# FFN with a Hadamard transform on eight cores: the hand-over from the up-projection to the second transform and the down-projection

**Trace summary.** One profiled execution on the slowest core, in us unless ns is written; L12 is line 12 of the kernel. 1 busy time (PEld: TensorE's weight loads), 2 busy tenths in 40 slices (PEclk: granted clock), 3 DMA queues, 4 the chain that ended last, 5 costly groups with the idle time before them and its releaser, 6 DMA issues.

```text
span 2042.5 us, 23410 instructions; the slowest of 8 cores (2037.0 to 2042.5 us)
## 1 busy us (share of the span) xinstructions
PE 1950.6 (95%) x9187; PEld 897.3 (44%) x9368; DVE 364.8 (18%) x523; ACT 395.9 (19%) x555; POOL 137.2 (7%) x249
## 2 busy tenths in 40 slices
PE   3779999999999999999999999999996999999999
PEld 2434444444444444444444444444442344444444
DVE  7961705000442010000010000010000000000000
ACT  5863021111112111111111111111113720000000
POOL 4000000000000000000000000000001000010100
PEclk9779999999999999999999999999997999999999
DMA  9920008462833987777878778787779067391840
GB/s 146 158 40 1 1 1 137 80 125 51 185 125 77 97 99 89 93 95 88 101 87 96 91 91 99 86 100 89 93 96 136 1 115 132 70 170 50 143 105 21
DMA packets 69865, 186.71 MB, mean 91 GB/s; under 512 B 7680, under 2 KB 24064, under 8 KB 67200
## 3 DMA queue, kind: packets, MB, share of 16 engines
q0 software_dynamic: 47568, 134.76, 44.0%
q1 hardware_dynamic: 17584, 42.05, 17.0%
q10 hardware_dynamic: 4608, 8.39, 1.3%
HBM read 286.36 MB, written 16.78 MB: 148 GB/s over the span
## 4 chain that ended last, share of the span: by engine, by line
PE 91%; DMA 4%; DVE 3%; issue 1%; POOL 0%; ACT 0%; DVEq 0%; SPq 0%; ACTq 0%; POOLq 0%
PE pp L728 22%; PE pp L693 22%; PE pp L684 22%; PE pp L609 8%; PE pp L662 5%; PE pp L638 5%; PE pp L599 3%; DVE bn L396 2%; DMA arena<-xT 2%; PE pp L673 1%; PE pp L704 1%; DMA arena<-arena 1%; DMA arena<-wvH 1%; PE pp L552 1%; DVE mx L413 1%
## 5 line engine op out<-in xcount | busy, mean ns | idle before, releaser
L684 PE MATMUL pp<-arena 128*128 128x512 bf16 x2007 | 459.9, 379 | 2.2
L693 PE MATMUL pp<-arena 128*128 128x512 bf16 x2007 | 459.9, 379 | 2.2
L728 PE MATMUL pp<-arena 128*128 128x512 bf16 x2007 | 450.6, 379 | 3.4 <-ACT arena L378 1.0
L728 PEld LDWEIGHTS pp<-arena 128*128 128x128 bf16 x2048 | 196.2, 98 | 252.5 <-issue 26.0
L693 PEld LDWEIGHTS pp<-arena 128*128 128x128 bf16 x2048 | 200.4, 98 | 241.6
L684 PEld LDWEIGHTS pp<-arena 128*128 128x128 bf16 x2048 | 200.3, 98 | 241.4
L492 DVE TENSOR_TENSOR arena<-arena,pp 128x512 bf16<-128x512 bf16 x128 | 88.1, 688 | 820.8 <-PE pp L693 808.0
L360 ACT ACTIVATE arena<-pp 128x512 bf16<-128x512 f32 x128 | 76.4, 597 | 764.1 <-PE pp L684 745.6
L609 PE MATMUL pp<-arena 128*128 128x512 bf16 x751 | 166.6, 379 | 1.0 <-issue 0.2
L609 PEld LDWEIGHTS pp<-arena 128*128 128x128 bf16 x768 | 74.5, 98 | 91.7 <-issue 3.4
L638 PE MATMUL pp<-arena 128*128 128x512 bf16 x502 | 110.3, 379 | 1.9 <-DMA arena<-wvH 1.4
(11 more groups left out here) (57 smaller groups left out, 752.2 us busy)
## 6 DMA issues: line engine op xcount, KB each, us to landing
arena<-w1H POOLq DMA_DIRECT2D x64, 512.0 KB, 5.6
arena<-w3H POOLq DMA_DIRECT2D x64, 512.0 KB, 5.5
arena<-w2H POOLq DMA_DIRECT2D x64, 512.0 KB, 6.6
arena<-xT POOLq DMA_DIRECT2D x32, 512.0 KB, 52.2
arena<-arena SPq DMA_DIRECT2D x128, 128.0 KB, 9.6
arena<-wvH POOLq DMA_DIRECT2D x16, 512.0 KB, 5.3
arena<-woH POOLq DMA_DIRECT2D x4, 2048.0 KB, 25.0
arena<-xT SPq DMA_DIRECT2D x8, 1024.0 KB, 6.0
```

The lines of the kernel that those rows point to most:

```text
L684: mm = e.matmul(bank[u % 2], w1_sb[a % 4][:, c, :], y2[:, c, tt * 512:(tt + 1) * 512], start=(c == 0), stop=(c == 15))
L693: mm = e.matmul(bank[2 + u % 2], w3_sb[a % 4][:, c, :], y2[:, c, tt * 512:(tt + 1) * 512], start=(c == 0), stop=(c == 15))
L728: mm = e.matmul(bank[4 * (p % 2) + tc], hp[:, b, (4 * tg + tc) * 128:(4 * tg + tc + 1) * 128], w2_sb[q % 16][:, b % 4, :], start=(b == 0), ...
```

**Starting point.**

- median of 3 runs: 2044.1 us (2043.31 to 2045.1)
- the profiled execution, its own time: 2044.07 us
- its span in the profile, slowest core: 2042.5 us (cores 2037.0 to 2042.5)
- TensorE (PE) busy: 1950.6 us, 95%
- TensorE on the chain that ended last: 91% (DMA 4%, VectorE 3%, issue 1%)
- VectorE / ScalarE / GpSimd busy: 18% / 19% / 7%
- mean granted TensorE clock by core: 0.98

**Computes.**

```python
x = x + attn(layernorm(x), Wq, Wk, Wv, Wo)          # (2, 4096, 2048)
# ffn, with W1, W3 (8192, 2048) and W2 (2048, 8192)
y = layernorm(x)
hidden = silu(y @ W1.T) * (y @ W3.T)                # 8192 features per token
hidden = fwht(hidden) / sqrt(8192)                  # Walsh-Hadamard over the features
x = x + hidden @ W2.T
```

**Patch.** Three things are moved. (1) The buffers of Wv blocks 2 and 3 are new ones in another part of the arena, and they are loaded earlier. (2) The last four chunks are computed first for token half 0 and then for token half 1, and each half is scattered by itself. (3) The second transform uses 64x64 quarters of the array: a step `t` covers one token half of two slices by four matmuls, each on its own quarter and into one half of the partitions of one of two banks; a burst is two steps. ScalarE evicts one bank of a step and VectorE the other. The order of features inside `hp` after the transform changes by this, and the rows of W2 are permuted on the host to match. Bursts 0 to 15 hold token half 0, and 16 to 31 half 1; they stand between groups of the first two passes of the down-projection, which waits for the half that it uses.

```diff
-UNITS = [(0, 0), (1, 0), (0, 1), (1, 1)] + [(a, tt) for a in range(2, NA) for tt in range(2)]
+TAIL = NA - 4
+UNITS = ([(0, 0), (1, 0), (0, 1), (1, 1)]
+         + [(a, tt) for a in range(2, TAIL) for tt in range(2)]
+         + [(a, tt) for tt in range(2) for a in range(TAIL, NA)])
...
+        wv_early = [carve(R0 + 88 * KB, BF16, 16, 128), carve(R0 + 92 * KB, BF16, 16, 128)]
...
+        def had_bank(u):
+            return 2 if u == 127 else 4 + u % 2
+
+        def burst_base(i):
+            return 4 if i < 18 else 0
...
-            e.wait_ge(s_ay, 32)
+            e.wait_ge(s_ay, 28)
             load_wv(2)
             load_wv(3)
             for i in range(4, 16):
+                if i == 6:
+                    e.wait_ge(s_ay, 32)
                 e.wait_ge(s_v, i - 3)
                 load_wv(i)
...
-            for a in range(NA):
+            for a in range(TAIL):
                 e.wait_ge(s_h1e, UNIT_OF[a, 1] + 1)
                 for s in range(2):
                     e.dma_start(out=hp[s * 64 + a:s * 64 + a + 1, :, :],
                                 in_=h1s[a % 2][s * 64:(s + 1) * 64, :]).then_inc(s_sc[a % 2], 16)
...
+            for tt in range(2):
+                for a in range(TAIL, NA):
+                    cols = slice(tt * 512, (tt + 1) * 512)
+                    e.wait_ge(s_h1e, UNIT_OF[a, tt] + 1)
+                    for s in range(2):
+                        e.dma_start(out=hp[s * 64 + a:s * 64 + a + 1, :, cols],
+                                    in_=h1s[a % 2][s * 64:(s + 1) * 64, cols]
+                                    ).then_inc(s_sct[2 * tt + a % 2], 16)
...
             def h1_evict(u):
                 a, tt = UNITS[u]
                 e.wait_ge(s_h, u + 1)
-                if a >= 2 and tt == 0:
+                if 2 <= a < TAIL + 2 and tt == 0:
                     e.wait_ge(s_sc[a % 2], 32 * (a // 2))
-                e.copy(h1s[a % 2][:, tt * 512:(tt + 1) * 512], bank[4 + u % 2]).then_inc(s_h1e, 1)
+                if a >= TAIL + 2:
+                    e.wait_ge(s_sct[2 * tt + a % 2], 32)
+                e.copy(h1s[a % 2][:, tt * 512:(tt + 1) * 512], bank[had_bank(u)]).then_inc(s_h1e, 1)
...
-            for b in range(64):
-                e.wait_ge(s_h64, b + 1)
-                e.activation(hp[:, b, :], pair[2 + b % 2][:, :], AF.Copy,
-                             scale=FWHT_SCALE).then_inc(s_h2e, 1)
+            def h2_evict(i):          # ScalarE; VectorE has the same for bank + 1 and slice 2k + 1
+                for j in range(2):
+                    t = 2 * i + j
+                    cols = slice((i // 16) * 512, (i // 16) * 512 + 512)
+                    k = t % 32
+                    e.wait_ge(s_h64, 4 * t + 4)
+                    e.activation(hp[:, 2 * k, cols], bank[burst_base(i) + 2 * j], AF.Copy,
+                                 scale=FWHT_SCALE).then_inc(s_h2e, 1)
...
+            def burst(i):
+                for j in range(2):
+                    t = 2 * i + j
+                    k = t % 32
+                    cols = slice((i // 16) * 512, (i // 16) * 512 + 512)
+                    bank_a = bank[burst_base(i) + 2 * j]
+                    bank_b = bank[burst_base(i) + 2 * j + 1]
+                    lo, hi = slice(0, 64), slice(64, 128)
+                    e.matmul(bank_a[lo, :], h64p[lo, 0:64], hp[lo, 2 * k, cols],
+                             start=True, stop=True).then_inc(s_h64, 1)
+                    e.matmul(bank_b[lo, :], h64p[hi, 64:128], hp[hi, 2 * k + 1, cols],
+                             start=True, stop=True).then_inc(s_h64, 1)
+                    e.matmul(bank_a[hi, :], h64p[lo, 0:64], hp[lo, 2 * k + 1, cols],
+                             start=True, stop=True).then_inc(s_h64, 1)
+                    e.matmul(bank_b[hi, :], h64p[hi, 64:128], hp[hi, 2 * k, cols],
+                             start=True, stop=True).then_inc(s_h64, 1)
...
-            e.wait_ge(s_sc[0], 32 * 32)
-            e.wait_ge(s_sc[1], 32 * 32)
+            e.wait_ge(s_sc[0], 16 * TAIL)
+            e.wait_ge(s_sc[1], 16 * TAIL)
+            e.wait_ge(s_sct[0], 64)
+            e.wait_ge(s_sct[1], 64)
+            e.wait_ge(s_h1e, 127)
+            burst(0)
+            had128(127)
+            e.wait_ge(s_h2e, 2)
+            e.wait_ge(s_h2d, 2)
+            burst(1)
             e.wait_ge(s_silu, 128)
             e.wait_ge(s_hid, 128)
             e.wait_ge(s_h1e, 128)
...
+            for i in range(16):                     # pass 0; down(p, b): 4 matmuls, as before
+                if i >= 1:
+                    e.wait_ge(s_h2e, 2 * i + 2)
+                    e.wait_ge(s_h2d, 2 * i + 2)
+                down(0, 4 * i)
+                down(0, 4 * i + 1)
+                if i == 14:
+                    e.wait_ge(s_sct[2], 64)
+                    e.wait_ge(s_sct[3], 64)
+                e.wait_ge(s_h2e, 2 * (i + 1) + 2)
+                e.wait_ge(s_h2d, 2 * (i + 1) + 2)
+                burst(i + 2)
+                down(0, 4 * i + 2)
+                down(0, 4 * i + 3)
+            for i in range(16):                     # pass 1
+                e.wait_ge(s_h2e, min(2 * (i + 16) + 2, 64) if i else 36)
+                e.wait_ge(s_h2d, min(2 * (i + 16) + 2, 64) if i else 36)
+                for b in range(4 * i, 4 * i + 4):
+                    down(1, b)
+                if 18 + i < 32:
+                    if i == 0:
+                        e.wait_ge(s_x3, 4)
+                    else:
+                        e.wait_ge(s_h2e, 2 * (17 + i) + 2)
+                        e.wait_ge(s_h2d, 2 * (17 + i) + 2)
+                    burst(18 + i)
```

More of the change, by code:

```diff
@@ L162, in build_program @@
         s_sc = sems("s_sc", 2)
+        s_sct = sems("s_sct", 4)
         s_h64 = sem("s_h64")
         s_h2e = sem("s_h2e")
+        s_h2d = sem("s_h2d")
         s_w2 = sems("s_w2_", 16)
@@ L172, in build_program, with wv_buf @@
         N_CST = 3
+        def wv_buf(i):
+            return wv_early[i - 2] if i in (2, 3) else wv_sb[i % 4]
+        def had_bank(u):
+            return 2 if u == 127 else 4 + u % 2
+        def burst_base(i):
+            return 4 if i < 18 else 0
         def kf_count(g):
@@ L188, in load_wv @@
             def load_wv(i):
-                e.dma_start(out=wv_sb[i % 4].rearrange("p c q -> p (c q)"),
+                e.dma_start(out=wv_buf(i).rearrange("p c q -> p (c q)"),
                             in_=wvH[i, :, :]).then_inc(s_wv[i % 4], 16)
@@ L266, in sp_program @@
                                 in_=h1s[a % 2][s * 64:(s + 1) * 64, :]).then_inc(s_sc[a % 2], 16)
-            e.wait_ge(s_sc[0], 32 * 32)
-            e.wait_ge(s_sc[1], 32 * 32)
+            for tt in range(2):
[8 more added lines that the diff above has]
+            e.wait_ge(s_sc[1], 16 * TAIL)
+            for k in range(4):
+                e.wait_ge(s_sct[k], 64)
             e.wait_ge(s_h, 128)
@@ L373, in act_program @@
                 h1_evict(u - 1)
+            def h2_evict(i):
[6 more added lines that the diff above has]
+                                 scale=FWHT_SCALE).then_inc(s_h2e, 1)
+            h2_evict(0)
             h1_evict(127)
-            for b in range(64):
-                e.wait_ge(s_h64, b + 1)
-                e.activation(hp[:, b, :], pair[2 + b % 2][:, :], AF.Copy,
-                             scale=FWHT_SCALE).then_inc(s_h2e, 1)
+            for i in range(1, 32):
+                h2_evict(i)
             for n in range(32):
@@ L492, in dve_program, with h2_evict, residual @@
                 e.tensor_tensor(sg[u % 4], sg[u % 4], bank[2 + u % 2], ALU.mult).then_inc(s_hid, 1)
-            for n in range(32):
+            def h2_evict(i):
+                for j in range(2):
+                    t = 2 * i + j
+                    cols = slice((i // 16) * 512, (i // 16) * 512 + 512)
+                    k = t % 32
+                    e.wait_ge(s_h64, 4 * t + 4)
+                    e.tensor_scalar_mul(hp[:, 2 * k + 1, cols], bank[burst_base(i) + 2 * j + 1],
+                                        FWHT_SCALE).then_inc(s_h2d, 1)
+            def residual(n):
                 p, tc = divmod(n, 4)
@@ L498, in dve_program @@
                 e.tensor_tensor(x3[n % 4], x3[n % 4], bank[4 * (p % 2) + tc], ALU.add).then_inc(s_x3, 1)
+            for i in range(18):
+                h2_evict(i)
+            for n in range(4):
+                residual(n)
+            for i in range(18, 32):
+                h2_evict(i)
+            for n in range(4, 32):
+                residual(n)
         def pe_program(e):
@@ L637, in pe_program @@
                     for hf in range(2):
-                        mm = e.matmul(bank[2 * (i % 4) + hf], wv_sb[i % 4][:, c, :],
+                        mm = e.matmul(bank[2 * (i % 4) + hf], wv_buf(i)[:, c, :],
                                       z_sb[:, c, hf * 512:(hf + 1) * 512],
@@ L672, in had128 @@
                     e.wait_ge(s_h1e, u - 1)
```

(44 more changed lines are left out.)

**After the run.** The edit saved 1.5% of the run time.

| | us |
|---|---|
| before, first comparison | 2044.3 |
| changed, first comparison | 2011.6 |
| ratio of the two, 95% interval | 0.9852 (0.9814 to 0.989) |
| changed, run again beside the variants | 2011.8; ratio 0.9838 (0.9818 to 0.9857) |
| profiled execution of the repeat, span of its slowest core | 2010.0 (cores 2006.1 to 2010.0) |

The change takes 32.6 us off, 1.6%. 2020.7 us had been forecast, with a range from 2009 to 2031, so the direction and the range held and the gain was larger than the 23.4 us forecast.

A forecast was written before the change was run, and what follows sets the result against it. TensorE was taken to bound the kernel where the change acts, except in the hole waiting for the last scatter. 15 + 8.5 + 1.4 - 1.5 = 23.4 us gained gave 2020.7 us, range 2009 to 2031.

The forecast's parts named there:

- the hole: After the last up-projection matmul: TensorE waits 17.7 us for the last scatter; about 19 us with a short wait before, 15 regained.
- no wait for the last scatter, with the half clock behind it: At the hand-over to the second transform: 15 us back, about 2.2 us for half clock, less 1.5 us for stalls.
- quarters in place of full matmuls: Second transform in pass 0: 34.2 us becomes 26 us for 32 bursts, giving 8 to 9 us, half clock included.
- no gap at each slice of pass 0: Pass 0 of the down-projection: 4.4 us of gaps counted in the transform's 34.2 us, booked within the 8.5 us gain.
- Wv blocks 2, 3 early: Value product: the Wv wait of 1.4 us goes.
- Its remainder: At the hand-over: burst 0, its evictions of about 0.6 us each, burst 1 and the last unit's copy stay, 3.5 us.
- The price of a burst: Second transform: 0.43 us streaming, 0.16 us at each of two switches, something for weight loads; 0.8 us, 26 for 32.
- 1.5 us of stalls: Last four units: two W2 loads per unit meet smaller scatters, and a staging buffer returns after two units, not three; 1.5 us lost.
- The strongest way to be slower: Second transform: quarters run one after another, 31 us lost against 16 to 17 gained, about 2059 us; slower overall 0.05.

**Why the prediction was right, and too small.**

The kernel went from 2044.3 to 2011.6 us, where 2020.7 had been forecast. The main cause is that TensorE no longer waits for the last scatter between the up-projection and the second transform. In the kernel before, 17.7 us of waiting stood there, with the clock at 0.50 in the hole; the first down-projection matmul came 20.8 to 22.0 us after the last up-projection matmul, and now it comes after 3.0 to 3.3. With the last four chunks computed and scattered by whole chunks again, and the quarters, the bursts and the early Wv blocks kept, the wait was back (17.1 us, then 7.7 us at half clock) and the kernel took 2032.8 us, 21 us more.

The tail of the kernel, from its last up-projection matmul to its last down-projection matmul, became 31.7 us shorter. How these divide, from the runs:

| part | forecast, us | measured, us | by |
|---|---|---|---|
| no wait for the last scatter, with the half clock behind it | 15 + 2.2 - 1.5 | 21.1 | whole chunks put back: tail 485.8 against 464.7 |
| quarters in place of full matmuls | } 8.5 - 2.2 | 6.4 | full matmuls put back: tail 471.1 against 464.7 |
| no gap at each slice of pass 0 | } | 4.2 | not measured alone, what remains of 31.7; 62 slices at 1.36 - 1.296 us would be 4.0 |
| Wv blocks 2, 3 early | 1.4 | 1.6 on the slowest core | value product 112.1 against 110.5; put back, 2.2 us more in all |

The first and the third part lean on each other: with whole chunks put back the half clock lasted 7.7 us, and in the kernel before about 5 us (from its mean clock of 0.83 over 14.6 us), so an estimated 1 us of the 21.1 belongs to the 4.2.

Point by point:

- That the hole would go was right. Its remainder was over-estimated. An estimate of 3.5 us was left in it for two bursts (a burst is two steps of four quarter matmuls), their evictions and the last unit, while the same two were also in the price of all 32 bursts. Measured from the end of the last up-projection matmul, the hand-over is about 2.9 us with both bursts in it (1.3 us), so only 1.6 us are its own: 1.9 us more gain.
- The price of a burst was set at 0.8 us: 0.43 of streaming, 0.16 for each of two changes of array form, and a little for weight loads. It is 0.66 us. The streaming part was right; the two changes together cost 0.23 us, and weight loads nothing that shows: 64x64 loads take 0.10 us each, and the eight of a burst start within 0.04 us of each other, all beside the first four matmuls. Over 32 bursts that is 4.9 us more gain.
- 1.5 us of stalls in the last units, where W2 loads and scatters meet, did not come: from 1485 to 1540 us TensorE was busy for 55.00 of 55 us. The DMA share is 1.07 in the last 15 of them, yet the half scatters land in 4.7 to 12.0 us (median 6.8, slowest core), and a staging buffer is needed again only 14.2 us (two units) after its eviction.
- These three make 8.3 us. The tail gained 31.7 us against 22 forecast for it, 9.7 us more. Of the other 1.4 us, 0.3 are rounding in the forecast and 0.9 a reading of the profile before that was wrong. The forecast took 1649.9 us for the end of pass 0 and set the time of all its 256 down-projection matmuls against the stretch that ends there. But the last slice's four matmuls only start at that point, since they wait for its eviction. So the stretch holds 252 of them, and the gaps in it were 5.3 us and not 4.4. Passes 1 to 7 had no gaps to give: on a core with every matmul in its records, 1792 of them filled 386.53 us, 0.216 us each. A rest of 0.2 us is open.
- Outside the tail the Wv gain of 1.6 us was offset by a start of the value product that was 0.6 us later on the slowest core of the run shown (400.5 against 399.9 us), and 0.2 us more go by behind the last matmul, so the spans differ by 32.5 us.
- The strongest way to be slower that was named was that the four quarters would run one after another. They don't: they start within 0.01 us of each other, and the next four 0.24 us later.
- That pass 0 lost time in gaps was read from the profile before, but it was not said why they should end, so that they came out as booked is luck in part. They end with the new order and evictions, not with the quarters: with full matmuls in the new order a group of 20 took 4.32 us, with no gap. Whether the shared and narrower eviction or the longer lead does it was not tried apart.

What a reader could have taken from the profile before: the hole had two parts. With the W2 loads held back until the scatter had landed, the kernel before took 2039.1 us and the hole shrank from 17.7 to 11.3 us. Such a reordering of loads alone gives about 6.5 us; the other 11.3 us of the hole went only when the first burst no longer depended on the last scatter.

The Trainium skill, TensorEngine Tiling, section "PSUM Bottleneck", warns that evacuation may become the limit once tiling has made TensorE four times as fast, and advises to use both ScalarE and VectorE. Here, with full matmuls turned into quarters for the second transform only, each of the two engines evicts two banks in each 4.11 us (1.09 and 1.29 us busy) and idles 2.8 to 3.0 us, so the trace neither hits that limit nor is near it.

**What to carry to other kernels.**

When a stage needs all of the stage before it, look at which half of the data it needs first, and let the last few units produce that half first: the exchange then lands under work that is left, and here the clock stayed at 1.00 as well. In this kernel the array quarters paid by the stretch: set the streaming that they save (here 0.43 us in a burst of two steps) against one fixed 0.23 us for leaving and rejoining the full array, and group steps as far as the banks allow (one and two steps in a stretch were measured, more were not). When estimating a chain, book each piece once, and check which instructions really lie inside the stretch that is divided up.

**What the runs showed of the hardware.**

- Going from the full array to 64x64 quarters and back cost 0.23 us, the same for one step of four matmuls as for two; about 0.10 us of it is seen on the way in and about as much on the way out. Four matmuls on the four quarters started within 0.01 us of each other and streamed their 512 columns together.
- After an idle stretch of 17 us TensorE ran at half clock for 7.7 us more, matmuls 0.43 us apart, and after one of 17.7 us for about 5 us (worked out from the mean clock of 0.83 over the next 14.6 us); after the two waits of 0.6 us at the new hand-over the clock was still 1.00.
- A scatter of 128 KB within SBUF took 9.6 us (median) to land in the FFN and 16.0 us beside ten W2 loads; with these held back until it had landed, about 10 us.
